# Softmax sums of the two largest query groups: the diagonal quads move from products with ones on TensorE to additions on VectorE

## What was changed

For groups 2 and 3 VectorE now adds the diagonal quad into `acc` as well (after the mask, in four additions of 512, 384, 256 and 128 elements, ahead of the split), and counts it as one more read of `pt`, which ScalarE waits for before it writes that slot of the ring again. TensorE drops the four products with ones over the diagonal quad; the two products over the halves are alone in `sm_ps` and start it. They come after the scores of quad 2 of the next head instead of quad 1, and the logarithm, the inverse and the normalisation follow at quad 2.

```diff
 def vector_summed(g, i):
-    return g >= VSUM_G and i < g
+    return g >= VSUM_G
 
 def vector_quads_before(p, h):
-    return sum(16 * group_of(pp) for pp in range(p) if group_of(pp) >= VSUM_G) + (
-        h * group_of(p) if group_of(p) >= VSUM_G else 0)
+    return sum(16 * (group_of(pp) + 1) for pp in range(p) if group_of(pp) >= VSUM_G) + (
+        h * (group_of(p) + 1) if group_of(p) >= VSUM_G else 0)
...
 # TensorE, weighted_values
-                    if vector_summed(g, i):
+                    if g >= VSUM_G:
                         mm.then_inc(eQ, 1)
                         return
-                    first = i == g if g >= VSUM_G else i == 0
+                    first = i == 0
...
-                            stop=(i == g and c == 3 and g < VSUM_G))
+                            stop=(i == g and c == 3))
...
                 def vector_sums(p, h):
                     x = 16 * p + h
+                    tensor.wait_ge(eSc, x)
                     tensor.wait_ge(eHl, vector_heads_before(p, h) + 1)
                     for w in range(2):
...
-                            start=False, stop=(w == 1))
+                            start=(w == 0), stop=(w == 1))
...
-                            if unsummed is not None:
+                            if unsummed is not None and i == 2:
                                 vector_sums(*unsummed)
...
 # ScalarE
-                            if last is not None and i == (1 if g >= VSUM_G else 0):
+                            late = last is not None and group_of(last // 16) >= VSUM_G
+                            if last is not None and i == (2 if late else int(g >= VSUM_G)):
                                 log_sum(last)
-                            if last is not None and i == min(1, g):
+                            if last is not None and i == (2 if late else min(1, g)):
                                 inverse_sum(last)
...
 # VectorE
+                def add_diagonal(k):
+                    po = (k % 3) * 2048
+                    vector.drain()
+                    vector.tensor_tensor(acc[:, 0:512], acc[:, 0:512], pt[:, po:po + 512], ALU.add)
+                    vector.tensor_tensor(acc[:, 640:1024], acc[:, 640:1024],
+                                         pt[:, po + 512:po + 896], ALU.add)
+                    vector.drain()
+                    vector.tensor_tensor(acc[:, 256:512], acc[:, 256:512],
+                                         pt[:, po + 1024:po + 1280], ALU.add)
+                    vector.tensor_tensor(acc[:, 896:1024], acc[:, 896:1024],
+                                         pt[:, po + 1280:po + 1408], ALU.add).then_inc(eAc, 1)
...
-                            if vector_summed(g, i):
+                            if vector_summed(g, i) and i < g:
                                 add_quad(k, i)
...
-                            if last is not None and i == min(g, VSUM_G):
+                            if last is not None and i == (1 if (p, h) == (2, 0) else min(g, 2)):
                                 normalise(last)
...
                             if i == g and g >= VSUM_G:
+                                add_diagonal(k)
                                 split_sum(p, h)
```

## The program it belongs to

```python
def reference(x, ...):                       # x: 8 x 2048 x 2048
    xn = layernorm(x)
    # attention: 16 heads of 128, 4 key/value heads, causal
    q, k, v = rope(rms_norm(xn @ Wq.T)), rope(rms_norm(xn @ Wk.T)), xn @ Wv.T
    bias = einsum('bhsr,bhtr->bhst', Rq, Rk) # heads 0-3 made symmetric, 4-11 as is, 12-15 zero
    scores = einsum('bhsd,bhtd->bhst', q, k) * scale + bias * graph_scale
    scores = where(causal, scores, finfo.min)
    attn = softmax(scores, axis=-1)
    s = einsum('bhst,bhtd->bhsd', attn, v) @ Wo.T
    # gate: feed-forward with ternary weights, 2048 -> 5632 -> 2048
    g = silu(((silu(xn @ gate_w.T * gate_s) * (xn @ up_w.T * up_s)) @ down_w.T) * down_s)
    return x + s * g
```

## The kernel as it stood

| what | value |
|---|---|
| time, median of 3 runs | 2717.32 us |
| lowest | 2715.2 us |
| the profiled execution's own time | 2716.95 us |
| its span, slowest core | 2715.3 us |
| span of the 8 cores | 2708.9 to 2715.3 us |
| granted TensorE clock of the cores | 0.996 to 0.998 |
| TensorE busy (PE) | 2657.4 us, 98% |
| VectorE busy (DVE) | 1987.2 us, 73% |
| ScalarE busy (ACT) | 904.9 us, 33% |
| chain that ended last | PE 93%, DVE 2%, ACT 1% |

### Its profile

One profiled execution on the slowest core, in us unless ns is written; L12 is line 12 of the kernel. 1 busy time (PEld: TensorE's weight loads), 2 busy tenths in 40 slices (PEclk: granted clock), 3 DMA queues, 4 the chain that ended last, 5 costly groups with the idle time before them and its releaser, 6 DMA issues.

```text
span 2715.3 us, 39300 instructions; the slowest of 8 cores (2708.9 to 2715.3 us)
## 1 busy us (share of the span) xinstructions
PE 2657.4 (98%) x12920; PEld 1195.8 (44%) x12920; DVE 1987.2 (73%) x2431; ACT 904.9 (33%) x1145; POOL 296.6 (11%) x558
## 2 busy tenths in 40 slices
PE   5999999999999999999999999999999899999998
PEld 3444444444444444444444444444444344443443
DVE  6588886677777776778877777776777235787883
ACT  3455551222222222010222222220010865666770
POOL 0000000111111102221000000012221000000000
PEclk9999999999999999999999999999999999999999
DMA  8955655699999836464754545535458559545347
GB/s 251 225 111 100 109 102 117 102 140 132 130 142 129 124 67 197 131 181 125 128 87 85 94 83 88 91 85 164 143 159 206 161 135 238 134 118 130 80 102 217
DMA packets 154549, 362.49 MB, mean 133 GB/s; under 512 B 24944, under 2 KB 70128, under 8 KB 151792
## 3 DMA queue, kind: packets, MB, share of 16 engines
q0 software_dynamic: 66208, 242.26, 46.4%
q1 hardware_dynamic: 88144, 117.71, 16.0%
HBM read 453.22 MB, written 77.60 MB: 195 GB/s over the span
## 4 chain that ended last, share of the span: by engine, by line
PE 93%; DVE 2%; ACT 1%; DMA 1%; issue 1%; DVEq 1%; ACTq 0%; SPq 0%; POOLq 0%
PE f_ps L1088 39%; PE d_ps L1044 19%; PE u_ps L1003 13%; PE w_ps L1220 6%; PE sc L1135 4%; PE o_ps L1178 4%; PE fin L1220 2%; PE vps L944 2%; PE sm_ps L1195 1%; ACT pt L1386 1%; PE sc L1125 1%; DMA xt<-x 1%; PE sc L1118 1%; PE u_sum L966 1%; PE sm_ps L1205 1%
## 5 line engine op out<-in xcount | busy, mean ns | idle before, releaser
L1088 PE MATMUL f_ps<-xs,w 128*128 128x512 bf16 x2112 | 484.7, 379 | 0.6 <-DVE w L1590 0.6
L1003 PE MATMUL u_ps<-xn,ring 128*128 128x512 bf16 x1664 | 370.9, 379 | 0.0
L1386 ACT ACTIVATE pt<-sc,st_bneg 128x1024 bf16<-128x1024 f32 (+1 forms) x320 | 298.7, 985 | 165.4 <-PE sc L1135 82.1
L1088 PE MATMUL f_ps<-xs,ring 128*128 128x512 bf16 x1408 | 332.8, 379 | 4.2 <-DVE rout L1667 2.7
L1088 PE MATMUL f_ps<-xn,w 128*128 128x512 bf16 x1408 | 318.3, 379 | 0.0
L1088 PEld LDWEIGHTS f_ps<-xs,w 128*128 128x128 bf16 x2112 | 206.6, 98 | 250.1 <-issue 1.1
L1003 PEld LDWEIGHTS u_ps<-xn,ring 128*128 128x128 bf16 x1664 | 161.2, 98 | 196.1 <-issue 4.5
L1044 PE MATMUL d_ps<-bring,aring 128*128 128x512 bf16 x1056 | 228.9, 379 | 0.1
L1088 PEld LDWEIGHTS f_ps<-xs,ring 128*128 128x128 bf16 x1408 | 137.6, 98 | 170.8 <-issue 5.2
L1088 PEld LDWEIGHTS f_ps<-xn,w 128*128 128x128 bf16 x1408 | 137.8, 98 | 166.1
L1220 PE MATMUL w_ps<-oring,ob 128*128 128x512 bf16 x768 | 186.8, 379 | 0.6 <-DVE ob L1910 0.6
(11 more groups left out here) (166 smaller groups left out, 3376.8 us busy)
## 6 DMA issues: line engine op xcount, KB each, us to landing
ring<-wg POOLq DMA_DIRECT2D x88, 512.0 KB, 9.0
ring<-wu POOLq DMA_DIRECT2D x88, 512.0 KB, 8.9
bstr<-wd_b POOLq DMA_DIRECT2D x176, 256.0 KB, 5.2
oring<-sp_o POOLq DMA_DIRECT2D x64, 512.0 KB, 7.2
wd_b<-wd POOLq DMA_DIRECT2D x44, 512.0 KB, 11.7
xt<-x SPq DMA_DIRECT2D x16, 1024.0 KB, 8.0
xw<-x SPq DMA_DIRECT2D x64, 256.0 KB, 5.9
y<-xw SPq DMA_DIRECT2D x64, 256.0 KB, 5.1
```

Source lines behind the costliest of these rows:

```text
L1003: mm = tensor.matmul(ups[:, po + q * 512:po + (q + 1) * 512], ring_ap(pc, ec * 128, 128), xn[:, ec * S + hh * 1024 + q * 512: ec * S + hh ...
L1088: mm = tensor.matmul(fps[:, bank * 512:(bank + 1) * 512], product_weights(n, k, ec), product_tokens(k, ec), start=(ec == 0), stop=(ec == 7))
L1386: scalar.activation(pt[:, (k % 3) * 2048 + a * 1024:(k % 3) * 2048 + a * 1024 + n], sc[:, a * 1024 + lo:a * 1024 + lo + n], AF.Exp, bias=b ...
```

## On the chip

Change in run time: +0.58%.

| | before | after |
|---|---|---|
| time, median (runs taken together) | 2715.8 us | 2731.76 us |
| ratio to before | | 1.0058, 95% interval 1.0045 to 1.007 |
| span of the 8 cores | 2708.9 to 2715.3 us | 2726.2 to 2730.2 us |

The change costs about 16 us (2731.76 - 2715.8). The medians are of five executions of each kernel, of which one each fell in the chip's slower state and doesn't count in the ratio. The page of the profile after is that of its slowest core, core 2: busy times, VectorE's row in 40 slices (a digit is the busy share in tenths), and the chain.

What follows compares the result with a forecast made beforehand. It took TensorE to bound the attention stage before the change and VectorE after it. About 15 us for overfilled VectorE, 6 us for uneven heads and 2 us for the last head led to 2740 us, range 2712 to 2764 us.

Steps and rivals of the forecast that it cites:

- The limit passes from TensorE to VectorE: Attention, 32 heads of the two largest groups: 1.97 us a head added overfills VectorE, which had waited 1.3 and 1.65 us.
- 0.65 and 0.3 us a head too much, about 15 us: Largest group and the group before, 16 heads each: VectorE's added work exceeds its waits, making the kernel about 15 us longer.
- The 0.55 us that TensorE saves buys nothing: Two largest groups: dropping four products with ones frees 0.55 us of TensorE a head, 17.6 us in all, without gain.
- 6 us more for the uneven heads: Two largest groups: surplus waiting in some heads doesn't pay for others, as only three quads of exponentials are buffered; 6 us.
- 2 us for the last head: Last head: its split sum comes 2 us later with TensorE waiting for it, costing 2 us.
- The later place hides their wait elsewhere: Heads other than the last: the later place of the products with ones hides their wait; no size given.
- 1.97 us a head: VectorE's four diagonal additions, estimated as 0.69 + 0.56 + 0.43 + 0.29 us, 63 us in all.
- 17.6 us of products that were to be saved: TensorE's four products with ones over each diagonal quad, 0.55 us a head; the gain if VectorE had room, about 2700 us.

## Looking back

### Why the prediction was right, and which of its terms were not

**The main cause.** The change gives VectorE 1.95 us more work a head (additions of 692, 551, 425 and 284 ns) on 32 heads, and takes about 0.55 us from TensorE. VectorE had less free time than that (1.3 to 1.65 us a head on the mean, by its waits before), so it became the engine that sets the pace in the heads from the fifth on: in heads 4-11 of the largest group it had waited 10.3 us for exponentials, and after the change it waited for no other engine there, while TensorE waited 5.2 us for the diagonal quad that VectorE masks. The whole went from 2715.8 to 2731.76 us (1.0058, 1.0045 to 1.007). With three of the four additions left out, and all else of the change kept, the kernel took 2705.55 us: the loss belongs to VectorE's work. With additions of the same sizes that don't read the exponentials, so that ScalarE didn't wait for them, it took 2732.2 us: the loss doesn't belong to the buffer that is held longer. With only the later place of the products over the halves it took 2713.43 us: that is not the cause either.

**By kind of head.** The heads differ in the relation products that TensorE makes for the bias of the scores. Time from one fold of the sums to the next, on one core, mean of the kind:

| heads | group 2 before | after | group 3 before | after |
|---|---|---|---|---|
| 0-3 (relation products on 64 rows) | 11.43 us | 10.88 us | 14.04 us | 13.60 us |
| 4-11 (on 32 rows) | 10.26 us | 10.41 us | 12.42 us | 12.98 us |
| 12-15 (none) | 9.30 us | 10.32 us | 11.28 us | 13.03 us |

Before, the pace followed TensorE's work, three values for three kinds. After, heads 4-15 share one value in each group (most are 10.32 and 12.94 us), though TensorE's work differs: that is the floor of VectorE, whose work is the same in each head of a group. Heads 0-3, whose TensorE work lies above the floor, kept the saving.

**"The limit passes from TensorE to VectorE": right.** Before, TensorE filled 99.36 of 99.36 us of heads 4-11 of the largest group; after, it filled 97.68 of 103.87 us, and VectorE went from 83.31 to 96.13 us. The waits of VectorE that had been counted as room vanished.

**"0.65 and 0.3 us a head too much, about 15 us": right in size, in part by luck.** VectorE's waits before, averaged over the heads, were taken as its room and set against the work added. The measured paces rose by 9.7 us over the 16 heads of group 3 (0.61 a head) and by 3.6 us over 15 heads of group 2 (0.24 a head). But by kind the room was far from the mean. I estimate it, in group 3, as the 1.95 us that were added less what the floor of 12.94 us lies above the pace before: 3.05 us in heads 0-3, 1.43 us in heads 4-11 and 0.29 us in heads 12-15. A mean lets the first pay for the last, which it can't; the next term shows what made up for that.

**"The 0.55 us that TensorE saves buys nothing": wrong for heads 0-3.** They became 0.55 us (group 2) and, but for the first, 0.54 us (group 3) shorter. This gain, 3.4 us in the two groups, offsets part of what heads 12-15 lost, so the mean over all heads forecast the sum well.

**"6 us more for the uneven heads": the term that was mis-sized.** The forecast added 15 + 6 + 2 = 23 us, and 16 us came; the 15 us alone already covered the 13.3 us by which the paces rose. The unevenness is there (heads 12-15 lost 1.0 and 1.75 us each), but heads 0-3 kept a gain that the allowance denied them: by kind, group 3 is -1.8 + 4.5 + 7.0 us (54.38 - 56.15, 103.87 - 99.36, 52.11 - 45.13). A sum by kind, with the longer of the two engines in each, would have needed no such allowance. (On this core the first fold also comes 1.9 us later, and what follows the last fold is 0.8 us shorter: 13.3 + 1.9 - 0.8 = 14.4 us of the 14.5 us by which its span grew.)

**"2 us for the last head", whose sum is split 2 us later while TensorE waits: right in size.** TensorE's wait for the last halves grew from 2.39 to 4.36 us.

**"The later place hides their wait elsewhere": right, but it had no price, and it has a large one.** With the products over the halves put back one quad earlier, the changed kernel took 2778.78 us, 47 us more. VectorE writes the halves later now, 6.1 us after it starts the mask against 4.2 us before, and the earlier place made TensorE wait for them 53.2 us in total (31 waits, up to 2.9 us), which delayed scores and exponentials, for which VectorE then waited 41.0 us (22.2 + 18.8). On the kernel before, where TensorE waited 4.4 us in all for the halves, the same move brought 2.7 us by the medians (ratio 0.999, 0.998 to 1.0). Not all of the 47 us is the wait: in 11 heads of the slowest core TensorE ran at a lower granted clock as well (0.79 to 0.89). On that core I estimate, from heads of one kind at either clock (13.84 us at 1.00, 15.52 us at 0.89), 31 us for the wait and 19 us for the clock, of the 50 us by which its heads took longer.

**A price checked.** The four additions were put at 1.97 us a head, by rows of 512 and 1024 elements, and took 1.95 us. VectorE's additions of 128 to 1024 elements took 284, 425, 551, 692 and 1225 ns. The Trainium skill, "VectorE: DVE Perf Modes", section "The TRN2 errata — SBUF-src ops pay a fixed extra latency per instruction", gives (N + 151) / 0.96 ns for such an addition in fp32, checked there at 512 and 2048 elements. Estimated by it, these sizes take 291, 424, 557, 691 and 1224 ns, and the trace agrees within 7 ns, also below 512 elements and where one operand is bf16.

### What to carry to other kernels

Before work is moved from the bounding engine to another, count in that stage what the other engine waits for others, per iteration and per kind of iteration: only that time is free, and once it is used up the saving on the first engine is worth nothing. VectorE showed 73% busy over the whole span here, and yet had on the mean only 1.3 to 1.65 us a head to give against 1.95 us, and in the heads without relation products far less (some 0.3 us in the largest group). And where a producer's chain becomes longer, move its consumer back in the in-order queue of the engine that reads it: here that was worth 47 us, some 30 of them by the wait alone, more than the 17.6 us of products that were to be saved.

### What the runs showed of the hardware that was not expected

VectorE sets the pace at well under 100% busy: in the heads of the largest group that it bounds it is busy 96.13 of 103.87 us (93%). The rest is short gaps, mostly in front of operations that need the result just written, before which the kernel drains VectorE (1.5 us over 16 for the fold of the sums, some 0.1 us each); the additions of 384 and 128 elements, which follow without a drain, show 0.0. So an engine at 93% in such a chain has no room.

In some stretches in which TensorE waits a lot its granted clock fell: 1.00 before in the last four heads of the largest group, 0.93 after the change, when TensorE was busy 41.26 of 52.11 us. With the products over the halves one quad earlier it was 0.89 there on the slowest core, TensorE busy 45.89 of 59.49 us; but on another core of that run, core 1, it stayed at 1.00 in the same heads, with TensorE busy 39.68 of 53.50 us. So the waiting alone doesn't tell whether the clock falls, and what does stays open. The means below 1.00 lie between its two levels (1.2 and 2.4 GHz), so part of the stretch ran at the lower one. After the change this cost little, since VectorE set the pace: the kernel whose additions don't read the exponentials had 0.98 there and took 52.05 us.
